# Clamp as a maximum over pairs, and the seed of the FFN norm's root kept in PSUM

### What is the reference?

```python
def l2norm(t):                       # q and k, 16 heads of 64, per token
    return t / jnp.maximum(jnp.linalg.norm(t, axis=-1, keepdims=True), 1e-12)

def ffn_layer(x, g, bln, W1, b1, W2, b2):
    mu = x.mean(-1, keepdims=True)
    var = ((x - mu) ** 2).mean(-1, keepdims=True)
    xn = (x - mu) / jnp.sqrt(var + 1e-05) * g + bln
    hg = xn @ W1 + b1
    a, gate = jnp.split(hg, 2, -1)
    return a * jax.nn.gelu(gate, approximate=False) @ W2 + b2

for i in range(6):
    x = attn_layer(shift_tokens(x), ...) + x
    x = ffn_layer(shift_tokens(x), ...) + x
```

### What does the change do?

The sums of squares get a second column per sum that holds 1e-24, written once at the start. The clamp is then a maximum over pairs (a reduction of 128x64x2) in place of an operation with a scalar. In the FFN norm the exponential that makes the seed writes into the mean's half of the PSUM bank, which has been read by then, and its square and the last Newton step read it there. The bank is given back after that last step (`ff_rooted`) and not after the one before it (`ff_weighed`).

```diff
@@ pe_wait_bank
             elif user == "mu":
-                e.wait_ge(s.ff_weighed, c[1] + 1)
+                e.wait_ge(s.ff_rooted, c[1] + 1)
@@ dve_sum_squares
-    e.tensor_reduce(b.ss[:, col:col + 16], sq, AX_X, ALU.add).then_inc(s.sq_summed, 1)
+    e.tensor_reduce(b.ss[:, col:col + 16, 0], sq, AX_X, ALU.add).then_inc(s.sq_summed, 1)
@@ dve_clamp
-    e.tensor_scalar(b.nx[:, :], b.ss[:, :], 1e-24, None, ALU.max).then_inc(s.clamped, 1)
+    e.tensor_reduce(b.nx[:, :], b.ss[:, :, :], AX_X, ALU.max).then_inc(s.clamped, 1)
@@ act_ff_seed
-    e.activation(w, w, ACT.Exp, bias=b.ff_consts[:, 1:2], scale=-0.5).then_inc(s.ff_seeded, 1)
+    seed = work_bank(b, k, "mu", 0)[:, 0:N_TOK]
+    e.activation(seed, w, ACT.Exp, bias=b.ff_consts[:, 1:2], scale=-0.5).then_inc(s.ff_seeded, 1)
     e.wait_ge(s.ff_seeded, k.c[1] + 1)
-    e.activation(b.ff_sq[:, :], w, ACT.Square, scale=2.0).then_inc(s.ff_squared, 1)
+    e.activation(b.ff_sq[:, :], seed, ACT.Square, scale=2.0).then_inc(s.ff_squared, 1)
@@ dve_ff_refine
-    e.scalar_tensor_tensor(w, a, 3.0, w, ALU.subtract, ALU.mult).then_inc(s.ff_rooted, 1)
+    e.scalar_tensor_tensor(w, a, 3.0, work_bank(b, k, "mu", 0)[:, 0:N_TOK], ALU.subtract, ALU.mult).then_inc(s.ff_rooted, 1)
@@ build
-        b.ss, b.rs = sb("ss", [P, 4 * HEADS]), sb("rs", [P, 4 * HEADS])
+        b.ss, b.rs = sb("ss", [P, 4 * HEADS, 2]), sb("rs", [P, 4 * HEADS])
...
+                dve.memset(b.ss[:, :, 1:2], 1e-24)
```

### What did one profiled run look like?

One profiled execution on the slowest core, in us unless ns is written; L12 is line 12 of the kernel. 1 busy time (PEld: TensorE's weight loads), 2 busy tenths in 40 slices (PEclk: granted clock), 3 DMA queues, 4 the chain that ended last, 5 costly groups with the idle time before them and its releaser, 6 DMA issues.

```text
span 3416.1 us, 108621 instructions
## 1 busy us (share of the span) xinstructions
PE 3315.1 (97%) x42631; PEld 2569.2 (75%) x43104; DVE 3131.4 (92%) x4801; ACT 3070.7 (90%) x5393; POOL 2754.7 (81%) x2749
## 2 busy tenths in 40 slices
PE   8998799999999999999999999999999999999997
PEld 6885577777777777777777777777777777777776
DVE  6886899999999999999999999999999999999994
ACT  5665799999999999999999999999999999999996
POOL 3433888888889888988988888898898888888882
PEclk9998999999999999999999999999999999999999
DMA  1000222122112212212211221222122222122111
GB/s 45 28 3 29 58 56 59 41 63 57 48 47 59 53 51 57 56 44 54 68 46 47 56 59 40 68 53 50 47 59 53 54 53 53 39 74 53 45 44 43
DMA packets 61706, 171.35 MB, mean 50 GB/s; under 512 B 9488, under 2 KB 21392, under 8 KB 60816
## 3 DMA queue, kind: packets, MB, share of 16 engines
q1 hardware_dynamic: 61200, 164.36, 19.1%
HBM read 21.72 MB, written 4.19 MB: 8 GB/s over the span
## 4 chain that ended last, share of the span: by engine, by line
PE 92%; DVE 3%; issue 3%; ACT 1%; POOL 1%; POOLq 0%; DVEq 0%; ACTq 0%
PE bank L969 11%; PE bank L1021 11%; PE bank L1037 10%; PE bank L1002 9%; PE bank L921 9%; PE bank L986 9%; PE bank L1361 7%; PE bank L922 7%; PE bank L920 4%; PE bank L1374 3%; PE bank L380 2%; PE bank L360 2%; PE bank L1346 2%; PE bank L345 2%; PE bank L1336 1%
## 5 line engine op out<-in xcount | busy, mean ns | idle before, releaser
L1286 POOL TENSOR_TENSOR rotbuf<-mbuf 128x512 f32<-128x512 f32 x768 | 971.5, 1276 | 319.7 <-PE bank L969 298.1
L1300 POOL TENSOR_TENSOR rotbuf<-rotbuf,rs 128x512 f32<-128x512 f32 x768 | 792.3, 1049 | 7.5
L1310 POOL TENSOR_TENSOR probs<-probs,rden 128x768 f32<-128x768 f32 x384 | 561.1, 1472 | 23.6 <-DVE rden L1252 23.6
L1063 ACT ACTIVATE sq<-bank 128x512 f32<-128x512 f32 x768 | 456.7, 595 | 100.6 <-PE bank L922 89.6
L1173 DVE TENSOR_TENSOR mbuf<-bank,table 128x512 f32<-128x512 f32 x768 | 519.2, 676 | 21.6 <-ACT sq L1063 15.8
L1174 DVE TENSOR_TENSOR mbuf<-bank,table 128x512 f32<-128x512 f32 x768 | 522.5, 680 | 0.0
L921 PE MATMUL bank<-weights,inputs 128*128 128x512 bf16 x1152 | 440.1, 382 | 40.8 <-issue 14.7
L969 PE MATMUL bank<-ident,rotbuf 128*128 128x128 f32 x3072 | 460.1, 281 | 6.5 <-DVE mbuf L1174 5.3
L1155 DVE TENSOR_REDUCE ss<-sq 128x16 f32<-128x1024 f32 x384 | 463.6, 1207 | 0.0
L1021 PEld LDWEIGHTS bank<-probs_t,vbuf 96*64 96x64 f32 x12288 | 389.5, 138 | 85.0 <-issue 57.2
L1021 PE MATMUL bank<-probs_t,vbuf 96*64 96x64 f32 x12288 | 442.5, 225 | 4.2 <-ACT probs_t L1128 3.9
(11 more groups left out here) (116 smaller groups left out, 6259.3 us busy)
## 6 DMA issues: line engine op xcount, KB each, us to landing
vbuf<-v_stage SPq DMA_DIRECT2D x192, 384.0 KB, 4.4
vbuf<-v_stage SPq DMA_DIRECT2D x192, 256.0 KB, 3.5
vbuf<-v_stage SPq DMA_DIRECT2D x96, 128.0 KB, 4.3
stage<-in_wqkv SPq DMA_DIRECT2D x36, 256.0 KB, 4.8
weights<-in_wo SPq DMA_DIRECT2D x6, 512.0 KB, 6.2
out_t<-weights SPq DMA_DIRECT2D x1, 2048.0 KB, 6.3
weights<-out_t SPq DMA_DIRECT2D x1, 2048.0 KB, 10.6
out_t<-weights SPq DMA_DIRECT2D x16, 128.0 KB, 2.2
```

Of the source, the lines that this page charges most:

```text
L1286: e.tensor_tensor(b.rot[:, u, :], b.m1[:, u % 2, :], b.m2[:, u % 2, :], ALU.add).then_inc(s.rotated, 1)
L1300: e.tensor_tensor(v, v, r, ALU.mult).then_inc(s.scaled, 1)
L1310: e.tensor_tensor(probs, probs, b.rden[:, p % 2, :].unsqueeze(2).broadcast_to([P, 8, BLOCK_K]), ALU.mult).then_inc(s.probs, 1)
```

### How long did it take before?

| | |
|---|---|
| time, median of three runs | 3415.38 us |
| span of the profiled execution | 3416.1 us |
| PE busy | 3315.1 us, 97% |
| DVE busy | 3131.4 us, 92% |
| ACT busy | 3070.7 us, 90% |
| POOL busy | 2754.7 us, 81% |
| chain that ended last | PE 92%, DVE 3%, issue 3%, ACT 1%, POOL 1% |
| from 1000 to 1200 us | PE busy 197.73 us, DVE 189.60, ACT 189.41, POOL 177.00; granted clock 1.00 |
| from 2500 to 2700 us | PE busy 197.69 us, DVE 189.50, ACT 189.54, POOL 174.49; granted clock 1.00 |

### Did it help?

About level: a run takes 0.3% less time than it did.

The changed kernel takes 3404.43 us (median of 7 runs, 3400.5 to 3410.41) against 3415.38 us before (median of 7, 3412.49 to 3417.46): a ratio of 0.997, with a 95% interval of 0.9959 to 0.9981. It is 0.3%, or 11 us, faster. The forecast was 3413.5 us, at least 3408.

A forecast was written before the change was run, and what follows sets the result against it. TensorE was taken to bound the deep layers, VectorE having about 5% slack. Of 94 us VectorE time removed, only some 1 to 3 us in ramp and drain would count: 3415.4 less about 2, predicted 3413.5 us, between 3408 and 3418.

The forecast's parts named there:

- TensorE hardly waits: Deep layers: in 2000 us the PE array waits only 10.0 us for issue, weight loads 11.2 us for VectorE's rotation.
- GpSimd waits for TensorE: Same 2000 us stretch: GpSimd waits 190.3 us for TensorE, so faster hand-over to GpSimd brings nothing.
- the two ends: The ramp into the deep layers, where TensorE waits for VectorE, and the drain: some 1 to 3 us left to gain.
- The sizes of the removed work: VectorE time saved at clamp and last Newton step: 0.65 + 0.33, near 1 us per instance, 94 us over 96 instances.
- both operations waited for GpSimd at SBUF: Clamp (843 ns median, 158 shortest) and last Newton step (751 against 425) wait for SBUF while GpSimd works.
- the later release of the bank: Should cost nothing: the Newton step ends 0.75 us before the transposes that take that bank, and will end earlier.
- The forecast's slow side: Seed's PSUM write and reads slow on ACT, TensorE waits some 0.1 us in 96 slots: about 3425 us; slower chance 0.04.

### Why was the prediction wrong?

**What it said.** That TensorE bounds the kernel, that the change takes about 1 us of VectorE time per instance, that little of it lies on the path because TensorE hardly waits and GpSimd waits for TensorE anyway, and that some 1 to 3 us are left at the two ends: 3413.5 us, 3408 to 3418, and 82% for a change within 0.2%. Measured were 3404.43 us, 11 us faster.

**The main cause.** A slot is one turn of the software pipeline, some 31.5 us. In each of 84 slots TensorE stalled 0.093 us at its transposes for a scaling of GpSimd, and GpSimd was late because it had waited 0.36 us for the last Newton step, which itself stood until a GpSimd operation was over. With one operand in PSUM that step takes 420 ns in place of 751, and the slot 31.480 us in place of 31.573. With the seed in PSUM alone the kernel took 0.9972 of the time before, against 0.997 for both parts; with the clamp alone 1.0005. With VectorE left as it was, and only GpSimd's multiplication moved behind its next scaling, the slot was 31.480 us too. These 84 slots give 7.8 of the 11 us; the other 3.7 came in nine late slots, along a path that starts at the same Newton step.

**What was right.** The sizes of the removed work: 0.65 and 0.33 us were forecast, 0.565 and 0.331 measured; the clamp came out at 278 ns and not 200. The reading that both operations waited for GpSimd at SBUF. That TensorE bounds the ordinary slot: once the 0.093 us are gone it is 31.480 us in four different kernels, with and without 0.28 us more VectorE work. That the later release of the bank costs nothing: the slot is 31.480 us with it and without it.

**The first step that failed: TensorE hardly waits.** It was read from the list of waits and the busy time. The stall is in neither. TensorE was busy for 988.44 of the 1000 us from 1000 to 2000 us before, and 988.43 after:

```profile
1000.00:2000.00 1000.00, 988.44 (x12334) 767.99 (x12493) 948.60 (x1426) 947.38 (x1647) 873.40 (x880) 1.00 0.22 53
...
1000.00:2000.00 1000.00, 988.43 (x12357) 768.58 (x12515) 931.02 (x1431) 945.17 (x1653) 874.55 (x885) 1.00 0.22 53
```

(columns: window, us, then busy us of TensorE's matmuls, its weight loads, VectorE, ScalarE, GpSimd, granted clock, DMA share and GB/s.) They are equal though the slots had become 0.3% shorter, since the modelled end of one matmul lies past the start of the next (273 ns for starts 109 ns apart) and covers a gap of 0.07 us. And the list put 11.2 us in 2000 us down to VectorE's rotation, which are still there after the change (10.9 us). The Trainium skill, page "Perfetto Trace Analysis", section "Identifying Performance Opportunities", warns that the busy share of matmuls is no good measure of how near TensorE is to its limit; the two equal busy times here agree. What showed the stall was the distance between the starts of neighbouring matmuls of one group.

**The second: GpSimd waits for TensorE, so a faster hand-over to it brings nothing.** It does wait 190.3 us in 2000 us for TensorE's transposes, up to 4.1 us at once, but at another place of the slot. From its multiplication in the FFN norm to the scaling that TensorE needs, nearly 9 us, it worked without a pause. Ahead of that stretch stood its wait of 0.36 us for the Newton step, 22.6 us in the same list, which the prediction did not follow:

```profile
POOL ff_xc L1474 <- DVE ff_w L1463: 22.6, 63, 0.4
```

Of the 0.41 us that the multiplication moved up, 0.25 reached the scaling, as a rotation of GpSimd in between then waited for TensorE itself.

**The third: the end of the last layer was not looked at.** There VectorE also adds the finished sequence to the outer residual (0.78 us, two SBUF operands), and seven slots are 31.970 us long, since TensorE waits for VectorE's rotation. Two slots of the drain behind them gained as much as they did. In the list of waits from 3110 to 3310 us before:

```profile
PEld bank L920 <- DVE mbuf L1174: 3.9, 7, 0.6
...
POOL ff_xc L1474 <- DVE ff_w L1463: 2.5, 7, 0.4
PE bank L920 <- DVE mbuf L1174: 2.2, 7, 0.3
```

The waits on L920 are gone from that view after the change, and TensorE's busy time in 200 us is 197.58 us against 195.37:

```profile
3100.00:3300.00 200.00, 197.58 (x2450) 152.24 (x2481) 190.25 (x291) 188.66 (x331) 172.36 (x172) 1.00 0.21 50
```

Here VectorE is the late one, but it is held by GpSimd: its addition ends 0.28 us after the GpSimd operation beside it, in all 12 cases of each trace that have one, and takes 412 to 420 ns in the four where none runs. One late slot before (the addition is L1512) and after (L1493):

```profile
3237.39 0.74 POOL L1474 TENSOR_TENSOR ff_xc<-ff_xc,ff_w 128x256 f32<-128x256 f32 x1 [0.36 <-DVE ff_w L1463]
...
3237.63 0.78 DVE L1512 TENSOR_TENSOR weights<-weights,x_stream 128x256 f32<-128x256 f32 x1
...
3224.94 0.73 POOL L1455 TENSOR_TENSOR ff_xc<-ff_xc,ff_w 128x256 f32<-128x256 f32 x1
3225.08 0.87 DVE L1493 TENSOR_TENSOR weights<-weights,x_stream 128x256 f32<-128x256 f32 x1
```

The length of the late slot follows the end of that addition (medians, us from the slot's start; with the multiplication moved, the operation beside it is the next scaling):

| kernel | GpSimd's operation ends | addition ends | late slot |
|---|---|---|---|
| before | 6.79 | 7.07 | 31.970 |
| clamp alone | 6.79 | 7.07 | 31.966 |
| seed in PSUM alone | 6.47 | 6.75 | 31.643 |
| both | 6.38 | 6.66 | 31.557 |
| before, GpSimd's multiplication moved | 6.89 | 7.17 | 32.067 |

So the 0.33 us of the seed came back because GpSimd's multiplication ended 0.33 us earlier. The clamp's 0.56 us of VectorE time brought nothing alone, and 0.09 us beside the seed, since the Newton step, and with it the multiplication, then came that much earlier. VectorE's own time counts here only behind the addition: a reduction of 0.28 us put there lengthened the late slot from 31.557 to 31.766 us. Nine slots give 3.7 of the 11 us.

**Where the gain was looked for.** The forecast had 1 to 3 us in the ramp and the drain and nothing in the ordinary slots. 84 ordinary slots gave 7.8 us, and two slots of the drain 0.8. Whether the ramp gave anything is not shown, as the start of the first slot scatters by 6.2 us between the traces.

**Where the rest of VectorE's 0.90 us went.** Into its own waits, in one ordinary slot: 0.31 us before the row maximum, for TensorE's scores; 0.05 before the Newton steps, for ACT's square; 0.27 before the sum of the exponentials, for ACT; 0.22 before the next rotation. The next rotation then starts at 9.320 us of the slot in both kernels. With a reduction of 0.28 us put back ahead of it, the ordinary slot stayed at 31.480 us.

The forecast's slow side, a seed in PSUM that is slow on ACT, didn't come: the exponential went from 509 to 478 ns and the square from 418 to 384.

### What carries over to other kernels?

In a kernel where every engine is nearly full, look in one slot for the stretch in which an engine works without a pause up to what the bound engine needs, and follow back the small wait ahead of it; a longer wait of the same engine elsewhere in the slot says nothing about it. Judge TensorE's stalls by the starts of neighbouring matmuls and by the slot's length, and not by its busy time. An operation that stands until another engine's ends isn't made to end earlier by an earlier start, so ask what pins its end before you count time saved ahead of it. With the clamp alone VectorE had 0.56 us less to do in each slot, and the kernel took 1.0005 of the time before.

### What did the runs show of the hardware?

- Two SBUF inputs on VectorE beside a working GpSimd pin the end, not the duration. The Newton step ended 0.28 us after GpSimd's scaling in the kernel before and with the clamp alone, whether it took 751 or 850 ns in the median. Without a GpSimd operation beside it, it took 424 to 426.
- The block goes both ways: in the late slots GpSimd's scaling beside VectorE's sum of two SBUF operands takes 1.23 us, against 1.05 otherwise. It took 1.22 us in the ordinary slots too once it had been moved beside the Newton step.
- The seed in PSUM made ACT faster too: the exponential that writes PSUM and the square that reads it took 0.03 us less each.
- The head of the kernel, which the change hardly touches, differed by up to 6.2 us between profiled executions (first slot of the deep FFN at 417.2 to 423.5 us); TensorE's time at 1.2 GHz in the first 400 us was 27 to 51 us, though not in the same order. Effects of some us in one profile are to be read slot by slot.
